# Expert loops with w1 and w3 as stationary operands and bodies of two or two and a half row tiles as moving operand

## The edit

w1 and w3 become the stationary operand: for each of eight chunks of 128 hidden columns, gate and up are computed with hidden columns on the partitions and the rows of two tiles (256 columns) moving. h then has the orientation that the second layer wants, and its transposes are gone. An expert with an odd number of tiles whose last one is at most half full has one wide body of 320 columns (two tiles and a half) in place of a pair; other odd counts are rounded up. A body's second layer runs two chunks behind its first. Scaling and adding y of a body happen in the next body. Three tiles are gathered and transposed for each body (the third as half a tile), whether it is wide or not. The order of w1 and w3 in HBM and the order in which their halves are split change with it. The two tiles ahead of the loops stay as they were, with strided operands.

```diff
-MOST_BLOCKS = 2 * TOKENS // P + E + WRITTEN
+PAIR_COLS = 2 * P
+WIDE_COLS = PAIR_COLS + P // 2
+PAIR_TILES = ((0, P), (P, P))
+WIDE_TILES = PAIR_TILES + ((PAIR_COLS, P // 2),)
+MOST = 2 * TOKENS // P
+BODY_ROWS = 3 * (PER // 2)
+NEVER = float(MOST)
+FIRST, END, PAIR_TURN, WIDE_AT, THIRD_AT, WIDE_TURN, FRESH_AT, WIDE_SO_FAR, WIDE_IN_ALL = range(9)
+ENTRIES, ENTRY_ROW = 9, 12
...
+            def gather_body(n):
+                pool.wait_ge(rows_set, n + 1)
+                nc.gpsimd.tensor_tensor(rows_taken[:, :], rows_now[:, :], no_shift[:, :], ALU.add)
+                pool.drain()
+                for j in range(3):
+                    nc.gpsimd.indirect_dma_start(
+                        x_body[:, j, :], None, found, bass.IndirectOffsetOnAxis(ap=rows_taken[:, j:j + 1], axis=0),
+                        bounds_check=P + TOKENS + 2 * P - 1, oob_is_err=True,
+                    ).then_inc(x_body_in, 16)
+            def add_tile(j, rows, added):
+                nc.gpsimd.indirect_dma_start(
+                    out, bass.IndirectOffsetOnAxis(ap=y_row[0:rows, j:j + 1], axis=0), y_tiles[j][0:rows, :], None,
+                    bounds_check=TOKENS + 3 * P - 1, oob_is_err=True, compute_op=ALU.add,
+                ).then_inc(added, 16)
+            def add_body(n):
+                pool.wait_ge(y_set, n)
                 nc.gpsimd.tensor_tensor(y_row[:, :], token_out[:, :], no_shift[:, :], ALU.add)
...
+                of = entries(pool, e)
+                wide_at = of[WIDE_AT]
+                with pool.Fori(of[FIRST], of[END]) as n:
+                    nth = pool.snap(n + 1)
+                    gather_body(nth)
+                    with pool.If(n == 0):
+                        pool.nop()
+                    with pool.Else():
+                        add_body(n + WRITTEN)
+                        with pool.If(n == of[THIRD_AT]):
+                            add_tile(2, P // 2, third_added)
+                        with pool.Else():
+                            pool.nop()
+                    pool.nop()
+            end = pool.value_load(table[0:1, (E - 1) * ENTRY_ROW + END:(E - 1) * ENTRY_ROW + END + 1], min_val=1, max_val=MOST)
...
+            def turn_pair(into):
+                for c in range(DC):
+                    for j in range(2):
+                        at = c % 2 * PAIR_COLS + j * P
+                        last = nc.tensor.transpose(bank[into[c // 2]][:, at:at + P], x_body[:, j, c * P:(c + 1) * P], ident[:, :])
+                last.then_inc(x_body_mm, 1)
+            def turn_last():
+                half = P // 2
+                for c in range(DC):
+                    last = nc.tensor.transpose(bank[X_LAST][:, c * half:(c + 1) * half], x_body[0:half, 2, c * P:(c + 1) * P], ident[0:half, 0:half])
+                last.then_inc(x_last_mm, 1)
...
+            def up_or_gate(k, which, cols):
+                s, j = k // OPS, k % OPS
+                into = bank[UP_BODY] if which else bank[GATE[k % 2]]
+                for c in range(DC):
+                    last = three(into[:, 0:cols], by_chunk[0][s][:, j, c, which, :], by_chunk[1][s][:, j, c, which, :],
+                                 xT_body_hi[:, c, 0:cols], xT_body_lo[:, c, 0:cols], c == 0, c == DC - 1)
+                return last
+            def y_of(k, tiles):
+                at = k % 3 * WIDE_COLS
+                w_cols = slice(k % 2 * COLS, (k % 2 + 1) * COLS)
+                for j, (first, rows) in enumerate(tiles):
+                    cols = slice(at + first, at + first + rows)
+                    last = three(bank[Y_BODY[j]][0:rows, :], h_chunk_hi[:, cols], h_chunk_lo[:, cols], w_hi[2][:, k // 2, w_cols],
+                                 w_lo[2][:, k // 2, w_cols], k == 0, k == IC - 1)
+                last.then_inc(y_chunk_mm, 1)
             pe.wait_ge(table_set, 1)
             with pe.Fori(0, E) as e:
                 split = [pe.snap(e * OPS + j + 1) for j in range(OPS)]
-                with blocks(pe, e) as g:
...
+                of = entries(pe, e)
+                wide_at = of[WIDE_AT]
+                with pe.Fori(of[FIRST], of[END]) as n:
+                    nth = pe.snap(n + 1)
+                    next_nth = pe.snap(n + 2)
+                    y_free = pe.snap(n + WRITTEN + 1)
+                    chunk = [pe.snap(n * IC + k + 1) for k in range(IC)]
+                    def y_chunk(k, tiles):
+                        pe.wait_ge(h_chunk_set, chunk[k])
+                        pe.wait_ge(lo_set[2], split[k // 2])
+                        if k == 0:
+                            pe.wait_ge(y_out, y_free)
+                        y_of(k, tiles)
+                    def body(cols, tiles):
+                        pe.wait_ge(xT_body_set, nth)
+                        for k in range(IC):
+                            pe.wait_ge(lo_set[k // OPS], split[k % OPS])
+                            up_or_gate(k, 0, cols).then_inc(gate_chunk_mm, 1)
+                            if k > 0:
+                                pe.wait_ge(h_chunk, chunk[k - 1])
+                            up_or_gate(k, 1, cols).then_inc(up_chunk_mm, 1)
+                            if k == 5:
+                                pe.wait_ge(x_body_set, next_nth)
+                                turn_pair(X_BODY)
+                            if k == IC - 1:
+                                turn_last()
+                            if k >= 2:
+                                y_chunk(k - 2, tiles)
+                        y_chunk(IC - 2, tiles)
+                        y_chunk(IC - 1, tiles)
+                    with pe.If(n == wide_at):
+                        body(WIDE_COLS, WIDE_TILES)
+                    with pe.Else():
+                        body(PAIR_COLS, PAIR_TILES)
+                    pe.nop()
...
+                    def silu_of(k, cols):
+                        act.wait_ge(gate_chunk_mm, chunk[k])
+                        nc.scalar.activation(act_g[:, k % 2, 0:cols], bank[GATE[k % 2]][:, 0:cols], ACT.Silu).then_inc(silu_chunk, 1)
+                    def chunk_high(k, cols):
+                        act.wait_ge(h_chunk, chunk[k])
+                        nc.scalar.activation(h_chunk_hi[:, k % 3 * WIDE_COLS:k % 3 * WIDE_COLS + cols], h[:, k % 2, 0:cols],
+                                             ACT.Copy).then_inc(h_chunk_high, 1)
+                    def fresh_high(k):
+                        q, j = k // OPS, k % OPS
+                        if j == 0:
+                            act.wait_ge(raw_in[q], arrived)
+                        act.wait_ge(up_chunk_mm, chunk[k])
+                        split_high(q, [j])
+                    def fresh_high_2(j):
+                        if j == 0:
+                            act.wait_ge(raw_in[2], arrived)
+                        act.wait_ge(y_chunk_mm, chunk[2 * j + 1])
+                        split_high(2, [j])
+                    def body(cols, turn):
+                        for k in range(IC - 1):
+                            silu_of(k, cols)
+                            chunk_high(k, cols)
+                            if turn:
+                                fresh_high(k)
+                            if k == 2:
+                                with act.If(n == of[FRESH_AT]):
+                                    split_high(1, [OPS - 1])
+                                    split_high(2, [2, 3])
+                                with act.Else():
+                                    act.nop()
+                            if turn and k in (4, 6):
+                                fresh_high_2(k // 2 - 2)
+                            if k == 4:
+                                normal_body(nth)
+                        silu_of(IC - 1, cols)
+                        act.wait_ge(x_body_mm, next_nth)
+                        act.wait_ge(up_chunk_mm, chunk[IC - 1])
+                        pair_high(0, X_BODY)
+                        chunk_high(IC - 1, cols)
+                        pair_high(1, X_BODY)
+                        last_high(next_nth)
...
+                    def chunk_product(k, cols):
+                        dve.wait_ge(silu_chunk, chunk[k])
+                        dve.wait_ge(up_chunk_mm, chunk[k])
+                        V.tensor_tensor(h[:, k % 2, 0:cols], bank[UP_BODY][:, 0:cols], act_g[:, k % 2, 0:cols], ALU.mult).then_inc(h_chunk, 1)
+                    def chunk_low(k, cols):
+                        at = slice(k % 3 * WIDE_COLS, k % 3 * WIDE_COLS + cols)
+                        dve.wait_ge(h_chunk_high, chunk[k])
+                        V.tensor_tensor(h_chunk_lo[:, at], h[:, k % 2, 0:cols], h_chunk_hi[:, at].bitcast(F32),
+                                        ALU.subtract).then_inc(h_chunk_set, 1)
+                    def body(cols, turn):
+                        take_body(e)
+                        next_rows(nth)
+                        for k in range(IC - 1):
+                            chunk_product(k, cols)
+                            if k == 0:
```

(172 more changed lines are left out.)

292 lines of the change are left out of this document (142 added, 150 removed).

## The program it belongs to

```python
xt = layernorm(x).reshape(-1, 512)                    # 2048 tokens
probs = softmax(xt @ gate_w.T)                        # 8 experts
expert_weights, expert_indices = top_k(probs, 2)      # two per token, then normalised
x1 = silu(einsum('ti,eoi->teo', xt, w1))              # w1, w3: (8, 1024, 512)
x3 = einsum('ti,eoi->teo', xt, w3)
expert_outs_all = einsum('teo,eio->tei', x1 * x3, w2) # w2: (8, 512, 1024)
out = sum over the two chosen experts of expert_weights * expert_outs_all
x = x + tanh(g_ffn) * out
```

## The kernel as it stood

| what | value |
|---|---|
| time, median of 3 | 787.1 us (786.49 to 787.72) |
| profiled execution, its own time | 790.63 us |
| its span | 788.6 us |
| PE busy | 752.2 us (95%), 3420 instructions |
| PE weight loads busy | 583.6 us (74%) |
| VectorE, ScalarE, GpSimd busy | 387.7, 310.7, 177.4 us |
| start of the last scaling of y on VectorE | 779.66 us |

### Profiler output for the unedited kernel

One profiled execution on the slowest core, in us unless ns is written; L12 is line 12 of the kernel. 1 busy time (PEld: TensorE's weight loads), 2 busy tenths in 40 slices (PEclk: granted clock), 3 DMA queues, 4 the chain that ended last, 5 costly groups with the idle time before them and its releaser, 6 DMA issues.

```text
span 788.6 us, 10661 instructions
## 1 busy us (share of the span) xinstructions
PE 752.2 (95%) x3420; PEld 583.6 (74%) x3421; DVE 387.7 (49%) x963; ACT 310.7 (39%) x513; POOL 177.4 (22%) x230
## 2 busy tenths in 40 slices
PE   7699798899999999999999999999999999999995
PEld 3594444677888888788888888888888878888884
DVE  3787689773652238222662284224723652283222
ACT  4888386312631136212541171124522631171221
POOL 3204716951111121111111111211111111112211
PEclk9758899999999999999999999999999999999998
DMA  8952254444461117421281156122731371111221
GB/s 313 411 219 108 107 214 171 169 147 135 133 240 27 27 36 251 129 37 27 60 313 27 27 147 226 30 39 38 291 82 27 118 255 27 27 27 27 40 37 30
DMA packets 23103, 94.53 MB, mean 120 GB/s; under 512 B 4336, under 2 KB 4592, under 8 KB 19248
## 3 DMA queue, kind: packets, MB, share of 16 engines
q1 hardware_dynamic: 14496, 70.54, 23.7%
q0 software_dynamic: 8448, 23.81, 14.5%
q10 hardware_dynamic: 144, 0.00, 0.0%
HBM read 74.02 MB, written 20.33 MB: 120 GB/s over the span
## 4 chain that ended last, share of the span: by engine, by line
issue 69%; DVE 10%; POOL 8%; PE 7%; POOLq 3%; DVEq 1%; ACT 1%; DMA 1%; SPq 0%
POOL out L491 5%; DVE front L1043 2%; POOL xtile L452 2%; PE bank L562 1%; PE bank L609 1%; POOLq L488 1%; POOLq L298 1%; PE bank L618 1%; PE bank L535 1%; PE bank L607 1%; DVE scratch L1018 1%; DVE w_lo L1220 1%; PE bank L525 1%; DMA front<-ctxT 1%; DVE scratch L1281 0%
## 5 line engine op out<-in xcount | busy, mean ns | idle before, releaser
L664 PE MATMUL bank<-w_hi,xT_hi 128*128 128x512 f32 x560 | 225.0, 402 | 0.6 <-DVE xT_lo L1388 0.6
L665 PE MATMUL bank<-w_hi,xT_lo 128*128 128x512 f32 x560 | 221.3, 395 | 0.0
L666 PE MATMUL bank<-w_lo,xT_hi 128*128 128x512 f32 x560 | 221.2, 395 | 0.0
L955 ACT ACTIVATE act_g<-bank 128x512 f32<-128x512 f32 x70 | 41.6, 595 | 280.5 <-PE bank L666 280.5
L666 PEld LDWEIGHTS bank<-w_lo,xT_hi 128*128 128x128 f32 x560 | 105.3, 188 | 25.5
L664 PEld LDWEIGHTS bank<-w_hi,xT_hi 128*128 128x128 f32 x560 | 105.5, 188 | 24.9 <-issue 0.8
L665 PEld LDWEIGHTS bank<-w_hi,xT_lo 128*128 128x128 f32 x560 | 105.6, 189 | 23.2
L664 PE MATMUL bank<-w_hi,hT_hi 128*128 128x512 f32 x280 | 116.6, 417 | 4.0 <-DVE hT_lo L1404 3.9
L487 POOL TENSOR_TENSOR y_row<-token_out,no_shift 128x1 int32<-128x1 int32 x35 | 6.5, 186 | 466.4 <-DVE token_out L1410 466.4
L1208 DVE TENSOR_TENSOR w_lo<-raw,w_hi 128x1024 fp32r<-128x1024 f32 x88 | 103.9, 1221 | 14.5 <-ACT w_hi L851 13.5
L1404 DVE TENSOR_TENSOR hT_lo<-bank,hT_hi 128x512 fp32r<-128x512 f32 x70 | 48.4, 691 | 127.0 <-ACT hT_hi L959 127.0
(11 more groups left out here) (250 smaller groups left out, 739.8 us busy)
## 6 DMA issues: line engine op xcount, KB each, us to landing
raw<-weights SPq DMA_DIRECT2D x24, 2048.0 KB, 7.6
raw<-xT SPq DMA_DIRECT2D x4, 1024.0 KB, 11.7
xb<-x SPq DMA_DIRECT2D x4, 1024.0 KB, 17.7
w_hi<-weights POOLq DMA_DIRECT2D x2, 2048.0 KB, 13.8
found<-xb SPq DMA_DIRECT2D x4, 1024.0 KB, 4.8
out<-xb SPq DMA_DIRECT2D x4, 1024.0 KB, 6.8
found<-scratch SPq DMA_DIRECT2D x1, 2092.0 KB, 30.2
front<-ctxT SPq DMA_DIRECT2D x4, 256.0 KB, 4.6
```

The costliest lines, as they stand in the source:

```text
L664: nc.tensor.matmul(out_ap, hi, hi_w, start=start, stop=False)
L665: nc.tensor.matmul(out_ap, lo, hi_w, start=False, stop=False)
L666: return nc.tensor.matmul(out_ap, hi, lo_w, start=False, stop=stop)
L955: nc.scalar.activation(act_g[:, s, :], bank[GATE[s]][:, :], ACT.Silu).then_inc(silu_set[s], 1)
```

## Expected

TensorE was taken to bound the expert loops. Pairs +24 us, wide bodies -13, h transposes -29 and x transposes +5 gave -13; entry and end give back some 5, net -8: 780 us, range 760 to 810.

## Timing with the edit

Run time went down by 2.2%.

The changed kernel takes 769.51 us (769.0 to 770.51), against 787.12 us before: a ratio of 0.9778, 95% interval 0.9761 to 0.9795, so 17.6 us less. The forecast was 780 us in a range of 760 to 810.

What follows compares the result with a forecast made beforehand.

Steps and rivals of the forecast that it cites:

- The transposes of h: Transposes ahead of the second layer, removed by the change: 33 times 0.88 us, 29 us less.
- TensorE as the bound: Expert loops: TensorE bounds them, one tile every 18.0 us, its matmuls and transposes following each other without a gap.
- The price of a matmul of 256 columns: First layer: 0.02 us paid per matmul, so 0.127 us each and 24.4 us a pair, 2.0 more than before.
- The transposes of x: Loop bodies: a third group of short transposes per body, three whole groups fewer in all, 5 us more.
- Wide bodies: First layer: 3 wide bodies estimated, each 29.4 us against 33.6 for three tiles, 4.2 less each, 13 us in sum.
- Few new waits: Loops: splits and products have 4.6 us per chunk on their engines, so few new waits are expected.
- Entry and tail: Longer tabulation, three gathers before the first body, two tiles scaled and added after the last matmul: some 5 us more.
- matmuls of 0.14 us: Strongest opposing case, first layer: weight loads do not hide behind 256 columns; 15 bodies lose 35 us more, time 814 us.
- that floor: First layer: a weight load, every 0.11 us in twenty small f32 matmuls, just hides behind 0.107 us of columns.

## Afterwards

### Why the forecast had the direction and less than half of the size

The main cause of the 17.6 us is that TensorE, which bounds the expert loops, has less to do in them: the loops take 567.7 us where they took 597.8. Two parts make that up. The transposes of h are gone: with as many transposes (of the identity matrix) put back into the changed kernel, its bodies are 28 us longer. And the first layer of the loops is 13 us shorter, where the forecast had it 11 us longer, as worked out below. Of these 41 us the transposes of x take back 7.5 (distances between starts give 1.47 us for each of 15 bodies against 0.44 for each of 33 tiles), new waits about 2 and the slow first matmuls of the first body 1.5; that leaves the 30 us.

- **TensorE as the bound: right.** Waits inside the loops are few before and after (about 4 and 6 us in all, read from distances between starts).
- **The price of a matmul of 256 columns: this is the step that failed.** The forecast took the 0.02 us that a 512-column matmul costs over its columns at 2.4 GHz as a fixed cost of each matmul, and got 0.127 us for 256 columns and 0.153 for 320. Measured are 0.1178 and 0.1465. The 0.02 us goes with the columns: from 256 to 320 and from 320 to 512 columns the distance grows by 0.448 us per 1,000 columns, and what is left over per matmul is 0.003 us. The first layer of a pair is then 192 x 0.1178 = 22.6 us against 96 x 0.2326 = 22.3, 0.3 more and not 2.0; that of a wide body 28.1 against 33.5 us, 5.4 less and not 4.2. Over 12 pairs and 3 wide bodies that is -13 us where the forecast had +24 - 13 = +11. With the first layer of the kernel before cut into halves of 256 columns, 1,680 more matmuls cost 2.5 us where 0.02 us each would make 34, so the error lies in the price and not in the new orientation.
- **Errors the other way hid more than half of that.** The price alone was 24 us wrong, and the forecast of 8 us less missed the measured 17.6 by only 10. The transposes of x cost 7.5 us more and not 5, the entry and the end 9.2 and not 5, waits and the slow clock some 3.5, for which it had nothing, the transposes of h 28 and not 29; the last 3 us are the slower profiled execution of the kernel before. That the miss was no larger is luck.
- **Wide bodies: right in number.** Three of them run, 46.20 us each against 53.9 for three tiles; that the last tiles of all three experts are at most half full was an estimate that no row showed, and it held. Without them the changed kernel takes 847.2 us.
- **The transposes of h: right, 28 us against 29, but only in this schedule.** Leaving them out of the kernel before gave 17.0 us of 31, because a wait of 0.34 us per tile for the low part of h opened behind the transposes of x. The changed kernel runs the second layer two chunks behind the first, and there the whole price is gained. The two are most likely not independent: part of what the transposes were worth seems owed to the new order of the work. That is read from these two kernels; the changed kernel with its second layer directly behind its first was not run.
- **Few new waits: nearly right.** In the four pair bodies that split weights TensorE waits 1.0 us for the normalised rows of the next body, which stand on ScalarE behind the splits; the forecast had no term for it. The wide bodies that split weights show no such wait. The timelines of TensorE and of ScalarE of the changed kernel:

```profile
599.98 0.28 PE L731 MATMUL bank<-xT_body_lo,w_hi 128*128 128x256 f32 x1
601.11 1.09 PE L754 MATMUL bank<-ident,x_body 128*128 128x128 f32 x8 [0.85 <-ACT x_body L1082]
```

```profile
596.94 1.99 ACT L958 ACTIVATE w_hi<-raw 128x1024 fp32r<-128x1024 f32 x2
598.84 2.22 ACT L1082 ACTIVATE x_body<-x_body 128x512 f32<-128x512 f32 x3
```

- **Entry and tail: right in sign, 5 us against 9.2.** The loops start 7.6 us later and the end costs 1.6 us more. The first body takes 38.7 us besides, 2.2 more than the others that split weights: its first sixteen matmuls run at the 1.2 GHz level, behind 7 us of holes, which costs 1.5 us, and a hole of 0.8 us follows. The first hole is the gathering and normalising of three tiles. The cause of the second, 3.6 us, was not shown by a run: with the weight transfers issued earlier it was 2.7 us and the time did not change, so they are at most a small part of it. The records of the DMA queues point to the instructions themselves. A packet of 16 KB of the instruction queue runs inside the hole, from 186.81 to 187.76 us, and the first matmul starts 1.67 us behind its end. With the weight transfers issued earlier such a packet ends at 188.36 us and the matmul starts 1.65 us behind it; with the transposes put back the two are 187.90 and 1.69, and the hole of 4.4 us between two matmuls of that kernel ends 1.37 us behind the next packet, at 195.02. The holes end in step with these packets, whatever their length. What would shorten them was not tried.
- **The range** of 760 to 810 us held the time, but its upper end rested on matmuls of 0.14 us, weight loads that do not hide. That was a real limit near by: with 128 columns moving in the changed kernel the matmuls are 0.112 us apart, so 256 columns, at 0.118, are just above what a weight load needs. The forecast had read that floor from twenty small f32 matmuls 0.11 us apart, and they did not show it: plain f32 matmuls of 512 columns are 0.429 us apart in the kernel before (103.29 and 103.72 us), so 128 columns take 0.107 of that time by themselves. The number was right by luck.

Scaling y in the next body was not tried by itself; TensorE shows no wait for the banks of y in the loops either way.

The Trainium skill, "TensorE: Matmul & The Clock Gate", section "Back-to-back issue gap", gives 2.5 ns per matmul above its columns at 2.4 GHz for an isolated one. The 3 ns found here are of that size; for 256 columns that formula would make 109 ns by estimate, and the measured 118 decides: here the columns themselves are dearer. For a stream of weight loads and matmuls the same section gives about 131 ns at 512 columns; the 233 ns measured here are far above it, and the measurement decides.

The Trainium skill, "TensorE: Matmul & The Clock Gate", section "LDWEIGHTS (loading the stationary operand)", gives columns over 1.2 as the nanoseconds of a load, which makes 107 ns for 128 columns by estimate. By that rule 256 columns at 2.4 GHz just cover one load; the trace agrees, with 0.112 us between matmuls of 128 columns.

### What to carry to other kernels

Price a smaller matmul from two widths of the same kind in the trace, not from one width and the nominal clock: the rest over the nominal time may go with the columns. In this kernel the operands could be exchanged at no cost to speak of, as the moving side still had enough columns to cover a weight load (256 do, 128 do not), and the exchange pays where it makes a transpose needless or lets ragged rows be cut finer than a whole tile. Take a removed instruction's time as gain only if what it hid, here the split of h, is hidden by something else. And when small matmuls are read as the floor of a weight load, ask first what their own moving columns take.

### What the runs showed of the hardware that had not been expected

- Matmuls on operands of this kind (f32 storage, each with its own weight load) cost 0.448 us per 1,000 columns in the first layer at full granted clock, 8% over 2.4 GHz, and some 3 ns each (those of the second layer, 512 columns, start 0.229 us apart before and after, a little less); in the kernel before, plain f32 matmuls with eight-column weights started 0.429 us apart with 512 columns, which is twice the 0.213 us at 2.4 GHz and next to nothing over it.
- The floor between such matmuls is 0.112 us, while one weight load is recorded as 0.19 us long: the length of the record is not the rate.
- The first entry of the new loops costs TensorE 3.6 us without a wait that its timeline names, 2.4 to 3.9 us in the four variants of the changed kernel, while the kernel before has 0.4 us there, in a wait for VectorE. In each of them the first matmul starts 1.65 to 1.69 us behind the end of a packet of the instruction queue. The granted clock of 180 to 200 us fell from 1.00 to 0.83.
